# Four graph layers on one core: the layer-3 mask shift and the last residual as accumulating transfers, eight couples masked by VectorE instead of five

**Profile.** One profiled execution on the slowest core, in us unless ns is written; L12 is line 12 of the kernel. 1 busy time (PEld: TensorE's weight loads), 2 busy tenths in 40 slices (PEclk: granted clock), 3 DMA queues, 4 the chain that ended last, 5 costly groups with the idle time before them and its releaser, 6 DMA issues.

```text
span 2535.5 us, 56744 instructions
## 1 busy us (share of the span) xinstructions
PE 2281.9 (90%) x23694; PEld 1528.0 (60%) x23813; DVE 2173.3 (86%) x4125; ACT 1944.8 (77%) x2161; POOL 167.5 (7%) x104
## 2 busy tenths in 40 slices
PE   3668999989999999999989899998989999998966
PEld 3557556575765658575665757656485765657341
DVE  3688799898988989898898989889898989989756
ACT  2758798787879878787987778788787878878714
POOL 0000001001000100100010010001001000100000
PEclk9788999999999999999999999999999999999978
DMA  6504133222323322232332123233222323101000
GB/s 129 134 18 118 42 85 77 62 74 43 102 68 85 83 65 64 43 101 68 85 84 66 62 43 101 68 85 76 60 77 42 102 68 85 45 33 52 9 17 9
DMA packets 192976, 172.80 MB, mean 68 GB/s; under 512 B 137168, under 2 KB 171088, under 8 KB 191696
## 3 DMA queue, kind: packets, MB, share of 16 engines
q1 hardware_dynamic: 191424, 135.61, 19.5%
q0 software_dynamic: 1296, 33.56, 6.5%
HBM read 151.78 MB, written 42.53 MB: 77 GB/s over the span
## 4 chain that ended last, share of the span: by engine, by line
PE 64%; DVE 14%; issue 9%; ACT 8%; DMA 3%; POOL 2%; SPq 1%; POOLq 0%; ACTq 0%; DVEq 0%
PE kp L821 15%; PE kp L804 10%; PE fp L707 9%; PE fp L646 9%; PE kp L797 6%; PE kp L752 3%; DVE weight L1317 3%; ACT ramp L994 3%; DMA shared<-shared 2%; DVE bstat L1127 2%; ACT weight L1037 2%; PE kp L749 2%; POOL bsmall L541 2%; PE fp L600 2%; PE fp L593 1%
## 5 line engine op out<-in xcount | busy, mean ns | idle before, releaser
L994 ACT ACTIVATE ramp<-s1row,tbig 128x1024 bf16<-128x1024 f32 x864 | 921.0, 1143 | 85.6 <-DVE weight L1317 85.5
L1037 ACT ACTIVATE weight<-kp,shift 128x1024 f32<-128x1024 f32 x512 | 543.9, 1114 | 196.2 <-PE kp L804 194.7
L1317 DVE TENSOR_TENSOR weight<-ramp,AT 128x2048 bf16<-128x2048 bf16 x512 | 609.6, 1221 | 75.9 <-ACT ramp L994 52.1
L821 PE MATMUL kp<-weight,w 128*33 128x512 f32 x2048 | 490.9, 600 | 9.5 <-ACT weight L1037 5.7
L707 PEld LDWEIGHTS fp<-vh_parts,weight 128*128 128x128 bf16 x8192 | 402.8, 100 | 130.5 <-DVE weight L1317 66.7
L707 PE MATMUL fp<-vh_parts,weight 128*128 128x102 bf16 x8192 | 431.9, 212 | 40.0 <-DVE vh L1325 24.7
L804 PE MATMUL kp<-shared 32*128 32x512 f32 x2048 | 298.0, 652 | 9.8 <-ACT weight L1037 7.5
L821 PEld LDWEIGHTS kp<-weight,w 128*33 128x33 f32 x2048 | 97.7, 110 | 321.4 <-issue 255.9
L646 PEld LDWEIGHTS fp<-features,weight 128*128 128x128 f32 x2048 | 234.9, 194 | 40.9 <-issue 40.3
L646 PE MATMUL fp<-features,weight 128*128 128x129 f32 x2048 | 240.7, 279 | 16.9 <-DVE weight L1228 16.9
L1456 DVE SCALAR_TENSOR_TENSOR weight<-AT,weight 128x1024 f32<-128x1024 bf16 x182 | 214.6, 1222 | 36.7 <-ACT weight L1037 36.7
(11 more groups left out here) (179 smaller groups left out, 2527.3 us busy)
## 6 DMA issues: line engine op xcount, KB each, us to landing
s1row<-s_rows_dram SPq DMA_DIRECT2D x128, 512.0 KB, 4.1
adj_bf_dram<-in_adj_dram POOLq DMA_DIRECT2D x15, 2048.0 KB, 13.7
x<-in_x_dram SPq DMA_DIRECT2D x16, 512.0 KB, 7.5
xfT<-s_row_dram SPq DMA_DIRECT2D x16, 512.0 KB, 3.6
shared<-shared SPq DMA_DIRECT2D x32, 256.0 KB, 3.5
out_dram<-elu SPq DMA_DIRECT2D x16, 512.0 KB, 4.5
adj_bf_dram<-in_adj_dram POOLq DMA_DIRECT2D x2, 1024.0 KB, 10.8
s_rows_dram<-weight SPq DMA_DIRECT2D x16, 32.0 KB
```

The lines of the kernel that those rows point to most:

```text
L821: last = pe.matmul(kp[side(h), 0, :], w3[:, (2 * J + x) * H3 + h, :], weight3[:, w % P_RING, x * HALF:(x + 1) * HALF], start=(J == 0 and x ...
L994: act.activation(ramp[:, u % R_RING, :], s1row[:, h % S_RING, :], ACT.Relu, bias=tbig1[:, jt, h:h + 1], scale=BIG).then_inc(ramp_ready.sem, 1)
L1037: act.activation(weight3[:, w % P_RING, :], kp[:, 1 + 2 * (w % 2):3 + 2 * (w % 2), :].rearrange("p a n -> p (a n)"), ACT.Exp, bias=shift3[ ...
L1317: dve.tensor_tensor(edges[:, u % B_RING:u % B_RING + 2, :], ramp[:, u % R_RING:u % R_RING + 2, :], AT[:, third, jt:jt + 2, :], ALU.min).th ...
```

**Timings so far.**

| what | value |
|---|---|
| median of 3 runs | 2535.16 us (2532.8 to 2535.92) |
| the profiled execution: its time, its span | 2537.21 us, 2535.5 us |
| granted TensorE clock, mean of the span | 0.965 |
| TensorE matmul busy | 2281.9 us (90%) |
| VectorE busy | 2173.3 us (86%) |
| ScalarE busy | 1944.8 us (77%) |
| GpSimd busy | 167.5 us (7%) |
| chain that ended last | PE 64%, DVE 14%, issue 9%, ACT 8%, DMA 3% |
| adjacency copy, GpSimd's queue, 2048 KB | 13.7 us from issue to landing |

**Computes.**

```python
# one graph; adj is int32 [1024, 1024] of 0 and 1, about 3% ones
x = layernorm(x + L0(x, adj))        # attention, one head, relu
x = layernorm(x + L1(x, adj))        # attention, eight heads, elu
x = layernorm(x + L2(x, adj))        # mean over neighbours, projections, layer norm, relu
# layer 3, H = 4 heads of width 32
Wh = einsum('bsf,hfd->bhsd', x, W)
scores = einsum('bhsd,bhtd->bhst', Wh, Wh) / sqrt(32)
scores = where(adj > 0, scores, NEG_INF)
out = einsum('bhst,bhtd->bhsd', softmax(scores), Wh)
x = layernorm(x + out)
```

**Modification.** The subtraction of 1 and the residual leave VectorE. Both become transfers with an accumulating add, issued by GpSimd: one adds a small tile of -1 (repeated) to the whole 2 MB adjacency buffer, one adds x3 to the layer's output. The residual of the last graph stays on VectorE. The couples masked by VectorE are eight instead of five. The adjacency copy of the graph after next moves behind the residual and the layer 0 reciprocal root in GpSimd's order. The order tables of all engines are new, and the last two sections have tables of their own.

```diff
-    MASKED = (10, 11, 12, 13, 14)
+    MASKED = (4, 6, 8, 10, 11, 12, 13, 14)
+        minus = sb("minus", [P, 2 * P], BF16)
-        mask3_made = signal("mask3_made", 1)
+        mask3_made = signal("mask3_made", 16)
+        residual3_added = signal("residual3_added", 16)
-        STAGE = (0, 0, 0, 0, 0, 0, 0, 0, 0, 0, 0, 0, 0, 0, 0, 0, 0, 0, 0)
+        STAGE = (0, 0, 0, 0, 0, 0, 0, 0, 0, 0, 0, 0, 0, 0, 0, 0, 0, 1, 1)
...
         ON_POOL = [
-            (dict(adjacency=3, rstd0=4, rstd1=5, rstd2=0, rstd3=1, rstd_tail=2),),
+            (dict(adjacency=6, mask3=1, residual3=3, rstd0=5, rstd1=7, rstd2=0, rstd3=2, rstd_tail=4),),
...
+            pool.memset(minus[:], -1.0).then_inc(consts_made, 1)
...
+            def layer3_mask(b, third):
+                if b == 0:
+                    pool.wait_ge(consts_made, 4)
+                pool.wait_ge(sum2_made.sem, sum2_made.of(b))
+                pool.dma_start(AT[:, third].rearrange("p t (c n) -> p (t c) n", n=2 * P),
+                               minus[:].unsqueeze(1).broadcast_to([P, T * T // 2, 2 * P]), accum_op=ALU.add) \
+                    .then_inc(mask3_made.sem, 16)
+
+            def layer3_residual(b):
+                pool.wait_ge(o3_ready.sem, o3_ready.of(b))
+                pool.dma_start(x4[:], x3[:, b % 2], accum_op=ALU.add).then_inc(residual3_added.sem, 16)
...
             def layer2_norm(b):
                 dve.wait_ge(brstd_ready.sem, brstd_ready.of(b, 2))
+                if b >= 2:
+                    dve.wait_ge(residual3_added.sem, residual3_added.of(b - 2))
...
-            def layer3_mask(b, third):
-
-                dve.wait_ge(sum2_made.sem, sum2_made.of(b))
-                dve.tensor_scalar(AT[:, third], AT[:, third], -1.0, None, ALU.add).then_inc(mask3_made.sem, 1)
-
             def layer3_masked(b, third, v):
                 for w in (2 * v, 2 * v + 1):
                     _, n, J = unit3(w)
+                    if w == 2 * masks(b)[0]:
+                        dve.wait_ge(mask3_made.sem, mask3_made.of(b))
...
-            def layer3_residual(b):
-                dve.wait_ge(o3_ready.sem, o3_ready.of(b))
-                dve.tensor_tensor(x4[:], x4[:], x3[:, b % 2], ALU.add).then_inc(back_last.sem, 1)
-                dve.wait_ge(back_last.sem, back_last.step())
+            def layer3_stats(b):
+                if b < NB - 1:
+                    dve.wait_ge(residual3_added.sem, residual3_added.of(b))
+                else:
+                    dve.wait_ge(o3_ready.sem, o3_ready.of(b))
+                    dve.tensor_tensor(x4[:], x4[:], x3[:, b % 2], ALU.add).then_inc(dve_last_added, 1)
+                    dve.wait_ge(dve_last_added, 1)
                 layer_stats(back_last, x4, tstat, tsmall, tvar_ready)
```

More of the change, by code:

```diff
@@ L372, in graph_stack @@
         dve_back = sem("dve_back")
+        dve_last_added = sem("dve_last_added")
         block = ctx.enter_context(nc.Block())
@@ L387, in graph_stack @@
                     (14,), (15,), (16,), (17,))
-        STAGE = (0, 0, 0, 0, 0, 0, 0, 0, 0, 0, 0, 0, 0, 0, 0, 0, 0, 0, 0)
+        STAGE = (0, 0, 0, 0, 0, 0, 0, 0, 0, 0, 0, 0, 0, 0, 0, 0, 0, 1, 1)
         STEPS = 109
         ON_PE = [
[L391 to L397, removed]
+            (dict(maxima1=93, maxima3=43, project0=[28, 29, 34], project1=91, project2=103, project3=41, scores3=[49,
+                 53, 56, 58, 66, 71, 76, 83, 85, 87, 90, 94, 97, 101, 104, 106], self2=0, self_weights=65, shift3=47,
+                 sources1=95, spread0=48, spread1=98, sum1=[19, 24, 25, 26, 35, 36, 37, 38], sum2=[1, 2, 3, 6, 9, 12,
+                 16, 17], top0=44, turn0=[10, 20], turn1=89, turn2=99, turn3=39, turn_back=32, unit0=[73, 74, 75, 78,
+                 79, 80, 81, 82], unit1=[4, 5, 7, 8, 11, 13, 14, 15, 18, 21, 22, 23, 27, 30, 31, 33, 40, 42, 45, 46,
+                 50, 51, 52, 55, 59, 60, 61, 62, 67, 68, 69, 70], values3=[54, 57, 63, 64, 72, 77, 84, 86, 88, 92, 96,
+                 100, 102, 105, 107, 108]),),
+            (dict(maxima1=-1, maxima3=12, project0=[-1, -1, -1], project1=-1, project2=-1, project3=11, scores3=[14,
+                 15, 17, 19, 21, 23, 25, 27, 29, 31, 33, 35, 37, 39, 41, 43], self2=1, self_weights=-1, shift3=13,
+                 sources1=-1, spread0=-1, spread1=-1, sum1=[-1, -1, -1, -1, -1, -1, -1, -1], sum2=[0, 2, 3, 4, 5, 6,
+                 7, 8], top0=-1, turn0=[-1, -1], turn1=-1, turn2=-1, turn3=10, turn_back=9, unit0=[-1, -1, -1, -1, -1,
+                 -1, -1, -1], unit1=[-1, -1, -1, -1, -1, -1, -1, -1, -1, -1, -1, -1, -1, -1, -1, -1, -1, -1, -1, -1,
+                 -1, -1, -1, -1, -1, -1, -1, -1, -1, -1, -1, -1], values3=[16, 18, 20, 22, 24, 26, 28, 30, 32, 34, 36,
+                 38, 40, 42, 44, 45]),),
@@ L398, in graph_stack @@
         ]
         ON_ACT = [
[L400 to L405, removed]
+            (dict(cut1=[83, 85], cut1_second=[89, 90], elu=66, exp3=[31, 32, 34, 35, 38, 39, 41, 42, 46, 47, 53, 54,
+                 58, 59, 62, 63, 64, 65, 68, 69, 71, 72, 74, 76, 77, 78, 82, 84, 87, 88, 91, 92], exps0=37, exps1=79,
+                 first2=86, out3=[49, 67, 81, 95], prepare0=48, project0=[15, 17, 25], project1=73, project3=26,
+                 ramps=[0, 1, -1, 2, 3, 4, -1, 5, 6, 9, 10, 11, 13, 14, 16, 18, 19, 22, 28, -1, 29, 30, -1, 33, 36,
+                 -1, 40, 43, 44, 45], ramps_ahead=[94, 96], second2=93, self2=8, sources1=75, sum1=[20, 21, 23],
+                 turn0=[7, 12], turn1=70, turn2=80, turn3=24, unit0=[50, 51, 52, 55, 56, 57, 60, 61], wide3=27),),
@@ new lines, in graph_stack @@
+            (dict(cut1=[-1, -1], cut1_second=[-1, -1], elu=-1, exp3=[4, 5, 6, 7, 8, 9, 10, 11, 12, 13, 15, 16, 17, 18,
+                 19, 20, 21, 22, 24, 25, 26, 27, 28, 29, 30, 31, 33, 34, 35, 36, 37, 38], exps0=-1, exps1=-1,
+                 first2=-1, out3=[14, 23, 32, 39], prepare0=-1, project0=[-1, -1, -1], project1=-1, project3=2,
+                 ramps=[-1, -1, -1, -1, -1, -1, -1, -1, -1, -1, -1, -1, -1, -1, -1, -1, -1, -1, -1, -1, -1, -1, -1,
+                 -1, -1, -1, -1, -1, -1, -1], ramps_ahead=[-1, -1], second2=-1, self2=0, sources1=-1, sum1=[-1, -1,
+                 -1], turn0=[-1, -1], turn1=-1, turn2=-1, turn3=1, unit0=[-1, -1, -1, -1, -1, -1, -1, -1], wide3=3),),
@@ L406, in graph_stack @@
         ]
         ON_DVE = [
[L408 to L414, removed]
+            (dict(affine2=22, columns1=[85, 86], cut1=[88, 89], cut1_third=[93, 94], divide1=73, elu1=77, finish0=74,
+                 finish1=65, finish3=26, head1=[7, 12, 18, 28, 39, 49, 57, 61], lengths3=34, low2=92, masked3=[-1, -1,
+                 -1, -1, 60, -1, 70, -1, 75, -1, 79, 82, 84, 87, 90, -1], maxima1=81, maxima3=35, maximum0=46,
+                 most0=36, norm0=76, norm1=80, norm3=27, out2=15, prepare=66, ramps=[2, 9, 31, 43, 51], relu2=24,
+                 rest2=91, shift0=54, shift3=38, shifts1=83, stats2=17, stats3=42, tail3=55, top0=32, top1=78,
+                 unit0=[62, 63, 64, 67, 68, 69, 71, 72], unit1=[0, 1, 3, 4, 5, 6, 8, 10, 11, 13, 14, 16, 19, 20, 21,
+                 23, 25, 29, 30, 33, 37, 40, 41, 44, 45, 48, 50, 52, 53, 56, 58, 59], z0=47),),
@@ new lines, in graph_stack @@
+            (dict(affine2=2, columns1=[-1, -1], cut1=[-1, -1], cut1_third=[-1, -1], divide1=-1, elu1=-1, finish0=-1,
+                 finish1=-1, finish3=4, head1=[-1, -1, -1, -1, -1, -1, -1, -1], lengths3=6, low2=-1, masked3=[10, 11,
+                 12, 13, 14, 15, 16, 17, 18, 19, 20, 21, 22, 23, 25, 26], maxima1=-1, maxima3=7, maximum0=-1,
+                 most0=-1, norm0=-1, norm1=-1, norm3=5, out2=0, prepare=-1, ramps=[-1, -1, -1, -1, -1], relu2=3,
+                 rest2=-1, shift0=-1, shift3=8, shifts1=-1, stats2=1, stats3=9, tail3=24, top0=-1, top1=-1, unit0=[-1,
+                 -1, -1, -1, -1, -1, -1, -1], unit1=[-1, -1, -1, -1, -1, -1, -1, -1, -1, -1, -1, -1, -1, -1, -1, -1,
+                 -1, -1, -1, -1, -1, -1, -1, -1, -1, -1, -1, -1, -1, -1, -1, -1], z0=-1),),
@@ L415, in graph_stack @@
         ]
         ON_POOL = [
-            (dict(adjacency=3, rstd0=4, rstd1=5, rstd2=0, rstd3=1, rstd_tail=2),),
+            (dict(adjacency=6, mask3=1, residual3=3, rstd0=5, rstd1=7, rstd2=0, rstd3=2, rstd_tail=4),),
+            (dict(adjacency=-1, mask3=1, residual3=3, rstd0=-1, rstd1=-1, rstd2=0, rstd3=2, rstd_tail=4),),
         ]
         ON_SP = [
-            (dict(adjacency=1, far=6, out=10, sources=[2, 3, 4, 5, 7], sources_ahead=[12, 13, 14], spread_row=9,
-                 store_row=8, store_sources=11, x=0),),
+            (dict(adjacency=0, far=5, out=10, sources=[2, 3, 4, 7, 9], sources_ahead=[12, 13, 14], spread_row=8,
+                 store_row=6, store_sources=11, x=1),),
@@ L422, in graph_stack @@
+            (dict(adjacency=-1, far=0, out=1, sources=[-1, -1, -1, -1, -1], sources_ahead=[-1, -1, -1], spread_row=-1,
+                 store_row=-1, store_sources=-1, x=-1),),
         ]
@@ L575, in step @@
                     load_adjacency(n + 1)
```

(8 more changed lines are left out.)

**Effect.** New time over old: 0.985, so faster.

The kernel after takes 2497.4 us (2494.8 to 2501.3, four runs) against 2535.5 us of the kernel before on the same chips: ratio 0.985, 95% interval 0.9833 to 0.9868. That is 38 us less. The profiled execution has a span of 2494.6 us.

What follows compares the result with a forecast made beforehand. TensorE was taken as the tighter engine and most of the chain. Of 42 us of matmuls removed, two thirds remain, 1.8 us in 15 graphs: 2535 less 27 is 2508 us, range 2472 to 2556 us.

Steps and rivals of the forecast that it cites:

- the main term: Three couples' mask matmuls leave TensorE: about 2.8 us per graph in 15 graphs, 42 us in all.
- a second term: Subtraction and residual leaving VectorE, and the new order tables: the prediction gave them no gain of their own, 0 us.
- one danger: Mask transfer takes well over 35 us or holds GpSimd, delaying layer 2's second root: 2583 us; chance of slower 0.23.
- two thirds: Share of TensorE's saving taken to remain with VectorE as tight: 1.8 us per graph, 27 us for 15 graphs.
- VectorE's load: VectorE loses subtraction and residual, gains six multiplications: 3.8 us more per graph, 57 us in all.
- The transfer's time: Mask transfer ahead of the first mask matmul: some 27 us, double the adjacency copy's 13.7 us, within about 35 us.

**Why the prediction was right, and where its steps were off.**

The prediction was 2508 us with a range of 2472 to 2556 us, and the kernel takes 2497.4 us, 38 us less than before. The direction and the main term held; a second term was missing, and one danger came by another way than was foreseen.

**The main cause of the gain** is TensorE's work: twelve mask matmuls per graph are gone. With five couples on VectorE instead of eight, and everything else as after, the kernel took 2524.9 us, so the three couples alone bring 27.5 us of the 38 us. TensorE's granted clock is not behind it: at full clock throughout, a period takes 146.8 us with five couples and 144.8 us with eight. Beside the kernel before, a full-clock period is 2.3 us shorter (147.20 to 144.88 us), and TensorE's busy time in it 2.4 us (139.3 to 136.9 us). The prediction had TensorE as the tighter engine (140.5 us busy in 149 us, VectorE 135.3 us), put 42 us of matmuls on it and said that two thirds would remain, 27 us. (Its 42 us took 0.8 us for a couple from a row of three matmuls, 0.81 us; the row of four has 1.03 us, which makes 46 us, and TensorE's busy time fell by 46 us.) The direction of this follows from its rows; the two thirds were a judgement without a calculation, so that it came within 1 us (27.5 us, 1.8 us per graph) is luck. With the subtraction and the residual on VectorE the same three couples bring 18.3 us (2584.1 to 2565.8 us). Why a third is lost was not isolated; VectorE ends at 138.8 us of work in 147 us, as much as TensorE.

**The missing term.** The prediction counted the subtraction and the residual only as room on VectorE for more masks, and gave the new order tables no term. With transfers, new orders and still five couples the kernel took 2524.9 us, 10.5 us under the kernel before, though TensorE does the same work. This is the step that was mis-sized: 0 us where 10.5 us were measured. Two things are in it. The stretch from the first root of layer 2 (GpSimd's reciprocal root for the normalisation) to the first mask matmul of layer 3 went from 33.3 to 30.9 us in that run, but the full-clock period only from 147.2 to 146.8 us, some 7 us for 15 graphs. And the clock fell less: in fourteen periods it stood at 1.2 GHz for 47.8 us before and never in that run (means of the whole run 0.966 and 0.972). In the kernel before, every period with a second such fall, some 35 us after the first root, takes 148.8 us or more. TensorE is busy 28.1 of the 33.3 us of the stretch just before one such fall, 26.8 of 33.3 us where none follows, and 25.4 of 30.9 us in the run with five couples. What sets off a fall was not tested.

Neither part brings the gain alone. The new orders without the transfers took 2584.1 us, 51 us more than the kernel before on the same chip, with the subtraction tried in one place only. The transfers in the old orders, issued where they disturb nothing, took 2534.4 us against 2533.5 us on the same chip: no gain, since VectorE then waits 39.3 us in all for ScalarE at the place where the subtraction stood. In the kernel before the subtraction filled a gap; the new orders close the gap, and where the subtraction was put back it stood on the chain of waits. Which moves of the tables close the gap was not separated. Nor do eight couples pay without tables that fit: in the old tables, with one used place moved, both transfers and eight couples took 2865.3 us.

**VectorE's load.** The prediction charged 3.8 us more per graph and expected it to cost a part of TensorE's saving. Busy time rose by 46 us in all, less than the 57 us forecast. Its 139 us set the 135.3 us of a 149 us window against a 147 us period; over exactly one period VectorE's work went from 133.6 to 136.7 us. In the new orders VectorE's work is dear if it stands on the chain: the subtraction and the residual, 3.5 us per graph, put back on VectorE cost 68 us with eight couples and 59 us with five. With eight couples 2.6 us per graph of it, 39 us, are there at equal clock; the rest goes with a lower granted clock (0.934 to 0.950 against 0.964 to 0.970). VectorE's work pays for itself where it replaces TensorE's.

**The transfer's time.** The prediction estimated some 27 us from twice the adjacency copy of 13.7 us, in about 35 us. It took 18.2 us. From its issue to the first mask matmul there were 29.3 us, not 35, and the mask lands about ten microseconds before this reader. The estimated 27 us would just have fitted, too.

**The danger.** The prediction's strongest way to a slower kernel was that the mask transfer comes late or holds GpSimd, so that the second root comes late: 2583 us. GpSimd's issue takes 3.2 us and the second root waits for VectorE, not for GpSimd (GpSimd is idle 9.25 us before it). But the issue slows VectorE. In the old orders the first normalisation of layer 2 ran beside it: eight instructions took 4.00 us instead of 2.14 us, the second root came 14.2 us after the first instead of 12.3 us, the period grew by 2.1 us and the kernel took 2571.7 us. With one wait that moves the issue behind the normalisation it took 2534.4 us. So such a danger is real and costs 37 us, by another way than the prediction gave. The kernel after escapes it by its order. Its timeline (start us, us):

```profile
1249.60 1.00 DVE L1368 TENSOR_REDUCE vh<-fp 128x272 f32<-128x816 f32 x1
1249.77 1.64 POOL L568 TENSOR_TENSOR bsmall<-bsmall,half_neg 128x8 f32<-128x8 f32 x1 [50.49 <-DVE bsmall L1182]
1250.52 3.48 DVE L1360 TENSOR_TENSOR weight<-ramp,AT 128x2048 bf16<-128x2048 bf16 x3
1251.35 3.23 POOL L589 DMA_DIRECT2D AT<-minus  x1
...
1253.92 2.30 DVE L1187 TENSOR_SCALAR yb<-yb,bsmall 128x128 f32<-128x128 f32 x8
...
1266.47 2.13 DVE L1187 TENSOR_SCALAR x<-yb,bsmall 128x128 f32<-128x128 f32 x8
...
1266.85 0.96 POOL L595 DMA_DIRECT2D elu<-x  x1 [0.45 <-DVE elu L1516]
```

Three tensor-tensor products of layer 1, which keep their 1.2 us each beside the issue, stand ahead of the normalisation. Only its start overlaps the issue, and it takes 2.30 us. The second normalisation keeps its 2.13 us while the mask transfer is still under way and although the short issue of the residual's transfer (0.96 us) runs beside it. So the traffic does not slow VectorE, and the slowing is shown for the 3.2 us issue alone.

The Trainium skill, page "SBUF — State Buffer", section "Who interferes with whom", says that VectorE's two-port modes, which tensor_scalar can enter, and GpSimd share a port pair, and that "Issue order, not op shape, decides who blocks." By that page the normalisation, a tensor_scalar, would be the one that waits if GpSimd's issue is ahead, and the tensor-tensor products would not, a point that the page marks as inferred. In the traces the normalisation is slowed and the products are not. They don't show a full block for 3.2 us: the eight instructions took 1.86 us more in all, none over 1.48 us.

**What to carry to other kernels.**

Work taken from an engine brings time only if it stood on the chain or if the order of the work is made anew around it. The same two transfers were worth nothing in the old orders and 59 us in the new ones (where the subtraction was tried in one place only), so look at what ends the wait where the piece stood before. When work moves between two engines that are nearly equally full, count the saving on the tighter one and expect less than all of it; here two thirds remained. A large transfer issued by GpSimd isn't free for VectorE while it is being issued (3.2 us for the 2048 KB one here): put tensor-tensor work of VectorE beside the issue, and keep normalisations with per-partition scalars away from it. Compare the granted clock of two kernels before a difference is put down to work: here up to 29 of 68 us went with it.

**What the runs showed of the hardware that was not expected.**

- Issuing the 2048 KB accumulating transfer kept GpSimd busy for 3.2 us, the 512 KB one for 0.95 us, and the 2048 KB adjacency copy for 0.59 us. The software queue's packets rose from 1296 to 69248 for 75.0 MB instead of 33.6 MB.
- Beside the 3.2 us issue, VectorE's tensor_scalar of 128x128 f32 took 808 ns in the median and up to 1480 ns, against 345 ns; beside a 0.96 us issue the eight took 2.13 us, as without one. Tensor-tensor instructions beside the issue kept their time (1.23 us for 128x1024 f32, 1.2 us for 128x2048 bf16).
- GpSimd's own small root took 2.56 us when VectorE had begun a tensor-tensor with both inputs in SBUF just before it, and 1.64 us when VectorE had begun a tensor_reduce that reads PSUM, though a tensor-tensor followed within the root (timelines of the kernels before and after).
- An accumulating SBUF-to-SBUF transfer of 2048 KB in bf16, from a repeated tile of 512 bytes per partition, landed in 18.2 us; one of 512 KB in f32 in 5.3 us, and in 12.2 us where it was issued 10.7 us behind the first.
